# TensorE and ScalarE take each column one part of the first layer later than VectorE multiplies it

## The edit

TensorE and ScalarE work on column c after part c + 1, behind which VectorE multiplies column c + 1. The last column stands behind the loop. VectorE adds a group of four columns one column later, since the filter's result comes one part later. No instruction is added or taken away.

```diff
--- before.py
+++ after.py
@@ -528,7 +528,7 @@
                 dve.tensor_tensor(weighted[:, col % 2, :, 0:K2, :].rearrange("p q k c -> p k q c"),
                                   pixels[:, col % NB, :, :].rearrange("p k (q c) -> p k q c", c=C),
                                   weights.unsqueeze(3).to_broadcast([P, K2, 4, C]), ALU.mult).then_inc(s_weighted, 1)
-                if j == 1 and big:
+                if j == 2 and big:
                     add_group(big - 1)
 
             def piece(u, name, i):
@@ -671,14 +671,15 @@
                     act.activation(mask[:, :].rearrange("p (w k) -> p w k", k=K2), z[:, :, 2 * K2:OFFS], ACT.Sigmoid)\
                        .then_inc(s_act, 1)
                     prepare(ACT.Sqrt)
-                elif name == "column":
-                    column(u * WS + i)
+                elif name == "column" and u * WS + i:
+                    column(u * WS + i - 1)
 
             act.wait_ge(s_setup, 1)
             prepare(ACT.Sqrt)
             for u, part in ORDER:
                 name, _, i = part.partition("-")
                 piece(u, name, int(i or 0))
+            column(UNITS * WS - 1)
 
 
         @block.tensor
@@ -871,14 +872,17 @@
                         pe.wait_ge(s_offb, 16)
                     offsets(u)
                 elif name == "column":
+
                     if u == 0 and i == 0:
                         pe.wait_ge(s_filt, 16)
                         pe.wait_ge(s_setup, 1)
-                    column(u * WS + i)
+                    else:
+                        column(u * WS + i - 1)
 
             for u, part in ORDER:
                 name, _, i = part.partition("-")
                 piece(u, name, int(i or 0))
+            column(UNITS * WS - 1)
             filtered(UNITS * WS - 1)
```

## What the kernel has to compute

```python
# x: (8, 32, 32, 64), float32
x = x + _L0_conv_ref(_gn(x), ...)      # 3x3 depthwise gates, Sobel gradients, 5 diffusion steps
x = x + _L1_conv_ref(_gn(x), ...)      # deformable 3x3 convolution
...
# the first layer, for h = _gn(x)
Dx, Dy = 1.0 / (gy * gy / LAM2 + 1.0), 1.0 / (gx * gx / LAM2 + 1.0)
D = 1.0 / (1.0 + 2.0 * Bx + 2.0 * By)
for _ in range(5):
    h = D * (c0 * h0 - 2.0 * E * h + cm_x * roll(h, 1, 2) + cp_x * roll(h, -1, 2)
             + cm_y * roll(h, 1, 3) + cp_y * roll(h, -1, 3)) + D * (2.0 * DT) * fsrc
...
# the second layer, for each of 9 taps: four pixels at an offset that is computed, weighted and summed
sampled = (v00 * (1 - dy) * (1 - dx) + v01 * (1 - dy) * dx + v10 * dy * (1 - dx) + v11 * dy * dx) * mask
out = jnp.einsum('bkcp,fck->bfp', col, w)
```

## Where the time went without the edit

| what | value |
|---|---|
| time, median of three runs (lowest to highest) | 1740.93 us (1738.39 to 1743.0) |
| the profiled execution's own time, its span | 1742.42 us, 1740.6 us |
| granted TensorE clock, mean of the span | 0.712 |
| TensorE (PE) busy with matmuls | 877.0 us, 50% |
| VectorE (DVE) busy | 528.6 us, 30% |
| ACT busy | 209.3 us, 12% |
| GpSimd (POOL) busy | 548.0 us, 31% |
| transposes of the columns (L696) | 1280 of 365 ns, 235.9 us |
| multiplies of the columns (L528) | 64 of 2550 ns, 163.1 us |
| TensorE idle ahead of the columns' transposes | 365.0 us, of which 260.3 us until L528 |
| chain that ended last, shares | PE 42%, issue 22%, unknown queue 15%, DVE 12% |

### One profiled run, no edit

One profiled execution on the slowest core, in us unless ns is written; L12 is line 12 of the kernel. 1 busy time (PEld: TensorE's weight loads), 2 busy tenths in 40 slices (PEclk: granted clock), 3 DMA queues, 4 the chain that ended last, 5 costly groups with the idle time before them and its releaser, 6 DMA issues.

```text
span 1740.6 us, 10571 instructions
## 1 busy us (share of the span) xinstructions
PE 877.0 (50%) x4112; PEld 662.1 (38%) x4112; DVE 528.6 (30%) x772; ACT 209.3 (12%) x403; POOL 548.0 (31%) x589
## 2 busy tenths in 40 slices
PE   7744167423774237732387324872248722587305
PEld 4332045412554125532265312652125622355305
DVE  4520055210551106511154111542016420163203
ACT  3020021101110011100111001111011110201001
POOL 0027500473005720057200672006710067100770
PEclk9956589656886558865598655986559865698657
DMA  5333200331003310123101231012310133001330
GB/s 168 114 102 105 83 0 4 88 104 50 3 13 84 105 45 3 25 78 105 39 4 28 81 105 33 3 28 86 105 30 1 28 93 104 23 1 28 99 107 21
DMA packets 61522, 101.27 MB, mean 58 GB/s; under 512 B 12248, under 2 KB 41632, under 8 KB 61472
## 3 DMA queue, kind: packets, MB, share of 16 engines
q0 software_dynamic: 27648, 75.53, 14.9%
q1 hardware_dynamic: 33824, 25.06, 5.7%
HBM read 79.76 MB, written 20.78 MB: 58 GB/s over the span
## 4 chain that ended last, share of the span: by engine, by line
PE 42%; issue 22%; another core or an unknown queue 15%; DVE 12%; SPq 5%; ACT 2%; DMA 2%; DVEq 0%; ACTq 0%
PE banks L693 29%; PE banks L696 13%; DVE weighted L528 6%; SPq L288 4%; DMA table<-corner_w 2%; DVE prod L462 1%; SPq L264 1%; ACT L659 1%; ACT gates L653 0%; DVE xn L377 0%; DVE xT L410 0%; DVE banks L468 0%; DVE banks L422 0%; DVE banks L420 0%
## 5 line engine op out<-in xcount | busy, mean ns | idle before, releaser
L342 POOL DMA_INDIRECT pixels<-table,index x576 | 544.9, 946 | 1152.6 <-DVE index L495 866.4
L696 PE MATMUL banks<-const,weighted 128*128 128x128 f32 x1280 | 235.9, 365 | 365.0 <-DVE weighted L528 260.3
L696 PEld LDWEIGHTS banks<-const,weighted 128*128 128x128 f32 x1280 | 218.6, 195 | 384.3 <-DVE weighted L528 258.3
L693 PE MATMUL banks<-prod,const 128*128 128x448 f32 (+2 forms) x720 | 209.2, 442 | 28.9 <-DVE prod L462 28.9
L693 PE MATMUL banks<-xn,const 128*128 128x64 f32 (+2 forms) x224 | 87.0, 480 | 195.7 <-issue 174.7
L528 DVE TENSOR_TENSOR weighted<-pixels,banks 128x2304 f32<-128x2304 f32 x64 | 163.1, 2550 | 54.6 <-remote 23.2
L631 ACT ACTIVATE sampled_T<-banks 128x512 f32<-128x512 f32 (+1 forms) x128 | 53.4, 436 | 884.0 <-PE banks L696 431.2
L693 PEld LDWEIGHTS banks<-prod,const 128*128 128x128 f32 x720 | 109.8, 193 | 111.4 <-issue 111.4
L693 PEld LDWEIGHTS banks<-xn,const 128*128 128x128 f32 x224 | 51.5, 261 | 230.7 <-issue 208.1
L693 PE MATMUL banks<-conv_w,xT 128*128 128x384 f32 (+1 forms) x384 | 102.8, 419 | 47.2 <-issue 47.2
L551 DVE SCALAR_TENSOR_TENSOR t_arr<-banks,b_more 128x512 f32<-128x512 f32 x8 | 5.5, 690 | 361.9 <-ACT banks L610 361.9
(11 more groups left out here) (99 smaller groups left out, 612.4 us busy)
## 6 DMA issues: line engine op xcount, KB each, us to landing
table<-corner_w SPq DMA_DIRECT2D x8, 1225.0 KB
pixels<-table,index POOLq DMA_INDIRECT x576
table<-xn SPq DMA_DIRECT2D x48, 128.0 KB, 2.9
table<-xn SPq DMA_DIRECT2D x16, 144.0 KB, 2.6
x<-x_in SPq DMA_DIRECT2D x32, 64.0 KB, 2.1
out_dram<-x SPq DMA_DIRECT2D x64, 32.0 KB
const<-const_in SPq DMA_DIRECT2D x1, 768.0 KB, 5.8
bn<-bn_in SPq DMA_DIRECT2D x1, 384.0 KB, 4.2
```

Of the source, the lines that this page charges most:

```text
L342: pool.indirect_dma_start(out=pixels[:, col % NB, k, :], out_offset=None, in_=table, in_offset=bass.IndirectOffsetOnAxis(ap=index[:, at:at ...
L693: return pe.matmul(dst, lhsT, rhs, start=start, stop=stop, skip_group_check=True)
L696: return pe.matmul(dst, data, moved, start=start, stop=stop, is_transpose=True, skip_group_check=True)
```

## A guess before measuring

It took VectorE and TensorE to wait for each other in turn around a column's multiply. Saving 17 us in each of seven images (119 us) plus 20 us under the gather took 1740.9 to 1602 us, range 1545 to 1665 us.

## Timing with the edit

Faster: a run takes 11.6% less time than it did.

The kernel with the change takes 1538.41 us (median of 8 runs, 1529.39 to 1542.68), the kernel before, run beside it, 1738.78 us (1736.39 to 1743.31). The ratio of the runs' means is 0.8837, with a 95% interval of 0.8815 to 0.8859. The profiled executions have spans of 1537.5 and 1740.6 us: 203.1 us less.

The account below looks back on a forecast made before the run.

Parts of the forecast that it names:

- Gates to the first diffusion step, 24 us instead of 34: From the end of the gates' first bank to the first diffusion step: 24 us, not 34, so 10 us less per image.
- The normalisation, 7 us from the waits of 3.58 and 3.42 us: In the normalisation parts, TensorE's waits for VectorE's multiply, 3.58 and 3.42 us, vanish: 7 us less per image.
- Under the gather, 3 of the 14 us between ACT's return and its copy of the gates' first bank: TensorE may do gradients and gates during the gather's waits; 3 of 14 us gained per image, 20 us in all.
- The stalls under the gather stay and end with it: During the gather, VectorE's 14.25 us and ACT's 47.51 us waits, ended outside the engines, stay and end with the gather.
- Nothing gained in the diffusion steps: In the diffusion steps the transposes already start without a wait, so no gain was counted there.
- The rival, stalls that grow with the number of TensorE's instructions under the gather, to 1750 us: Stalls under the gather follow TensorE's instruction count, growing by over 17 us per image, to some 1750 us; slower: chance 0.04.

## Review

### Why the prediction was right in its mechanism and too small in its size

**The main cause.** TensorE no longer stands behind VectorE's multiply of a column. Its idle time that this multiply ended ahead of the transposes fell from 260.3 us to 3.8, at the same number of instructions. The period of an image (from its positions, VectorE's write of `index`, to the next image's) fell from 215.1 to 186.2 us, with 12.2 us less from the gates' first bank to the first diffusion step, 10.6 less from the last step to the positions, 7.7 less under the gather, and 1.5 more in the diffusion steps. With only the columns of the two coefficient parts taken late the kernel took 1654.1 us, with only those of the normalisation and position parts 1671.6, with only the two at the start of the gather 1689.6, beside 1725.9 us for the kernel before. With one gathered tap of nine the same change of order still took the kernel from 1128.2 to 919.2 us, so the gain isn't made by the gather.

**The forecast** was 1602 us, within 1545 to 1665; it was 1538.4. Direction and places were right, and the sum was 64 us short: 139 us forecast, 203 us in the profiles. The steps that failed are two sizes: the gain under the gather, put at 3 us for each image and measured at 7.7, and that of the normalisation, put at 7 us, the waits alone, and measured at 10.6. Over seven images the first makes 34 us of the miss and the second 25; the gates make 15, and the diffusion steps, put at nothing, take 11 back. Term by term:

- *Gates to the first diffusion step, 24 us instead of 34.* It is 22.3 us, a gain of 12.2 instead of 10 us for each image.
- *The normalisation, 7 us from the waits of 3.58 and 3.42 us.* This term was mis-sized: 10.6 us. Only the idle time was counted, and the transposes were carried over at their old duration. But they were long because of the slower clock that the idle time left behind. The granted clock in the kernel before, in the stretches around the first of the two waits (columns: stretch, length, busy time and instructions of each engine, PEclk, DMA share, GB/s):

```profile
716.00:720.00 4.00, 2.43 (x11) 1.26 (x10) 1.39 (x2) 0.00 (x0) 0.00 (x0) 1.00 0.00 0
720.00:724.00 4.00, 0.42 (x3) 0.39 (x3) 3.79 (x4) 0.63 (x1) 0.00 (x0) 0.75 0.00 0
724.00:728.00 4.00, 4.00 (x21) 4.00 (x20) 0.00 (x0) 0.60 (x1) 0.00 (x0) 0.50 0.13 33
```

Within the wait (720.04 to 723.61), with TensorE idle, it leaves full speed (2.4 GHz) for 0.50 (1.2 GHz), and the transposes and the filter behind it take 4.53 and 1.65 us. With the change it stays up:

```profile
640.00:644.00 4.00, 2.69 (x16) 1.87 (x17) 1.50 (x4) 0.00 (x0) 0.00 (x0) 1.00 0.00 0
644.00:648.00 4.00, 3.78 (x35) 3.59 (x33) 3.29 (x3) 1.40 (x3) 0.00 (x0) 1.00 0.01 2
```

They take 2.35 and 1.23 us. From the end of the sum's matmuls to the first matmul of the squares it was 9.4 us (720.04 to 729.42) and is 3.1 (643.59 to 646.67): 3.6 us of wait, and 2.6 us of shorter transposes and filter. Around the second wait, of 3.42 us, it is another 4.2 us. The Trainium skill, in "TensorE: Matmul & The Clock Gate", Part 1, says that the slow state is the default and activity releases it; the trace agrees, with 0.50 behind the wait and 1.00 without it.

- *Under the gather, 3 of the 14 us between ACT's return and its copy of the gates' first bank.* The largest miss: 7.7 us. The forecast took it that TensorE might do gradients and gates there, but counted little of the gates' first bank. In fact TensorE had finished that bank when ACT came back for good: ACT squared the last gradient bank at 765.58 and copied the gates' first bank at 766.07 us. Before, ACT waited 7.97 us for TensorE's matmuls (L693) ahead of that copy, at 862.22 us. In image 4 some 13.6 of the 14.1 us went, while ACT's return came 4.4 us later after the index (102.1 instead of 97.7 us).
- *The stalls under the gather stay and end with it.* Half right. The long ones of ACT stayed, the three of VectorE (46 us) went. But ACT's alone set the end: with the sums 15 us and the turned edges 41 us earlier, t_arr, VectorE's next step, which needs ACT's squared gradients, still came 103 us after the index. With one tap gathered of nine it came 24 us after it, so the gather holds this stretch, and not the work in it. GpSimd issues an image's 72 gathers in 89.7 us before and after the change (in image 4 after the change from 665.04 us, the last at 753.81). In image 1 the stalls fell on other work: t_arr came 25 us after the index and the first diffusion step 125 us after it, as in the other images (125 to 129 us).
- *Nothing gained in the diffusion steps.* 1.5 us more for each image. In image 4 the first step takes 8.19 us instead of 5.16, and the clock is at 0.50 in it:

```profile
782.00:786.00 4.00, 3.11 (x29) 2.87 (x28) 3.85 (x4) 1.60 (x5) 0.00 (x0) 1.00 0.02 4
786.00:790.00 4.00, 2.78 (x14) 1.85 (x12) 3.93 (x6) 0.00 (x0) 0.00 (x0) 0.69 0.13 33
790.00:794.00 4.00, 4.00 (x11) 2.17 (x9) 1.25 (x2) 0.00 (x0) 0.00 (x0) 0.50 0.00 0
```

  A kernel that leaves only columns 3 and 4 in their places took 1563.2 us, 0.9037 of the kernel before, against 0.8837 for the whole change. The transposes wait for nothing there either; but three columns then stand in a stretch that TensorE fills, and none in the gap of the part behind. The steps took 39.8 us there, against 36.4 with the whole change and 34.9 before.
- *The rival, stalls that grow with the number of TensorE's instructions under the gather, to 1750 us.* TensorE did stall there more (392.5 us of "issue" ahead of the gradients' and gates' matmuls, 72.6 + 319.9, against 174.7 + 47.2 = 221.9 before), but in image 4 nearly all of it lies under ACT's own waits (686.7 to 741.1 and 742.4 to 765.6 us), and the stretch still became 7.7 us shorter.

**What stays open.** The three partial orders (normalisation and positions, coefficients, start of the gather) gave 54, 72 and 36 us beside the kernel before on the same chip, 162 together, where the whole change gives 200. Their periods in the profiles, 204.7, 201.4 and 208.2 us, lie 10.3, 13.6 and 6.8 us under the 215.0 of before: 30.7 us for each image, beside 28.9 for the whole. The two accounts part by the 13 us by which the kernel before was faster on the chip of those runs, counted three times (39 us). That this is the reason is not shown: no profile of it was taken there, and all that is on record is that its mean granted clock was 0.719 to 0.723 there, beside 0.712. What holds up ACT and TensorE while pixels are gathered is open too.

### What to carry to other kernels

When an engine's queue holds a consumer right behind a slow producer on another engine, and independent work stands behind the consumer, move the consumer one slot later, and look where each moved piece comes to stand: it is free in a gap and costs its whole length in a stretch that its engine fills. Count with the waits also the slower clock that they leave behind: here 2.6 us on top of 3.6. And find first what ends a stretch: with the columns of the normalisation and position parts alone taken late, three stalls of 46 us vanished under the gather and the stretch grew no shorter, since ACT's wait set its end.

### What the hardware showed that wasn't expected

While pixels were gathered, engines without anything in the profile to wait for stood still: TensorE issued one matmul every 2.80 us (703.25, 706.05, 708.85 us and so on), and ACT stood for 54 us, with the DMA engines busy at a mean share of only 0.36 (700 to 740 us). With one tap of nine gathered these waits were gone and "issue" fell from 26% to 4% of the chain that ended last.

The page also lists two DMA queues of the kind "instruction", with 33 and 17 packets in the span. One might suppose that the engines wait for instructions behind the gather's packets. The view of the DMA between 682 and 783 us speaks against it: it lists the gather's queue alone, with 2862 packets. No packet of the kind "instruction" moved in that time, and yet ACT came back at 741.06 and TensorE was at its full pace again from 765.55 us. So no packet that moved then ended these waits, and what did end them stays open.
